# First attention: roots of two pairs together, ahead of the weight blocks, weights a pair sooner, maxima ahead of the next tokens

## What was changed

GpSimd waits for a pair's variances and, from the fourth pair on, for the gate's variances of the pair three before it, and takes all four roots in one pair of instructions, ahead of the low parts; the slots of `mv` and `rs` are laid out so that the four lie side by side (eight slots in place of six). ScalarE and GpSimd treat the weight quarters one pair sooner: three quarters of the first block before the loop, and those of block i + 1 in step i, in the order 0, 2, 3, 1. VectorE takes the maxima of a pair ahead of normalizing the next pair's tokens, and its own weight quarter before the sums. The third pair of x comes in by a transfer of its own. ScalarE's wait for the low part of the causal weights moves to the first exponentials of the encoders, and TensorE does eight fill products ahead of the first unit's shift.

```diff
@@ -252,6 +252,7 @@
                                     "gveps", "grstd", "g", "gm", "gmean"))
         mask_ready, neg_ready, g_sums, g_centred = a_m01, a_neg, a_sm, a_sn
+        ORDER = (0, 2, 3, 1)
         g_prod, g_log, g_fill, g_dve, g_exp, g_words, g_ready = (
             sem("g_" + n) for n in ("prod", "log", "fill", "dve", "exp", "words", "ready"))
@@ -333,6 +335,13 @@
         ctx_a = ((ctxb[:, 0, :], ctxb[:, 1, :]), (ctxc[:, :], ybo[:, 1, :]), (x1[:, :], x1b[:, :]))
         PAIRS = B // 2
+        LAST_GATES = {PAIRS - 3: 4, PAIRS - 2: 8, PAIRS - 1: 16}
+
+        def pair_slot(i):
+            return 4 * (i % 2)
+
+        def gate_slot(i):
+            return 4 * ((i + 1) % 2) + 2
 
         def gate_ps(i):
@@ -352,11 +361,12 @@
             sp.dma_start(ctx_a[1][1], ctx_d[:, 3 * D:4 * D]).then_inc(ctx_in[1][1], 16)
             sp.dma_start(stage[:, 2, :], w_d[:, 2 * QCH:3 * QCH]).then_inc(w_in[2], 16)
+            sp.dma_start(x[:, 4 * D:6 * D], x_d[:, 4 * D:6 * D]).then_inc(x_third, 16)
             sp.dma_start(stage[:, 3, :], w_d[:, 3 * QCH:4 * QCH]).then_inc(w_in[3], 16)
             sp.dma_start(ctx_a[2][0], ctx_d[:, 4 * D:5 * D]).then_inc(ctx_in[2][0], 16)
             sp.dma_start(ctx_a[2][1], ctx_d[:, 5 * D:6 * D]).then_inc(ctx_in[2][1], 16)
             sp.dma_start(kraw, kst_d).then_inc(kst_in, 16)
-            sp.dma_start(x[:, 4 * D:], x_d[:, 4 * D:]).then_inc(x_in2, 16)
+            sp.dma_start(x[:, 6 * D:], x_d[:, 6 * D:]).then_inc(x_in2, 16)
             sp.dma_start(idx_i[:, 0, :], ib_d).then_inc(idx_in, 16)
             sp.dma_start(idx_i[:, 1, :], it_d).then_inc(idx_in, 16)
@@ -365,8 +375,6 @@
             sp.dma_start(s12_bias, sv_d[:, 0:D].broadcast_to([128, D])).then_inc(sv_in, 16)
             sp.dma_start(s3_bias, sv_d[:, D:2 * D].broadcast_to([128, D])).then_inc(sv_in, 16)
-            sp.wait_ge(cst_ready, 1)
-
             def bias_rows(e):
                 sp.dma_start(vec[:, ds(e * V_EXP + 2 * D, V_EXP - 2 * D)],
@@ -385,15 +393,15 @@
             assert E == PAIRS // 2
             for i in range(PAIRS - 1):
+                if i == 1:
+                    sp.wait_ge(cst_ready, 1)
                 if i % 2 == 1:
                     bias_rows(i // 2)
-                next_quarter(i, 0)
-                next_quarter(i, 1)
+                for q in ORDER:
+                    next_quarter(i, q)
                 if i + 3 < PAIRS:
                     next_ctx(i, 0)
                     next_ctx(i, 1)
-                next_quarter(i, 2)
-                next_quarter(i, 3)
             bias_rows(E - 1)
             sp.wait_ge(a_s, B)
@@ -544,9 +552,12 @@
 
                 n = counts(i)
-                slot = 2 + 2 * (i % 2)
+                slot = gate_slot(i)
                 for j in range(2):
-                    pe.wait_ge(a_grstd, n[j])
+                    if i in LAST_GATES:
+                        pe.wait_ge(a_grstd, LAST_GATES[i])
+                    else:
+                        pe.wait_ge(a_rstd, 2 * (i + 4))
                     xb = (i * 2 + j) * D
                     for c in range(KC):
@@ -814,6 +825,10 @@
                 if encodes(f):
                     hidden(f, 0, *ex(-1))
+                if n < 0:
+                    for _ in range(8):
+                        mm(ps[:, 5, :], identb[:, :],
+                           identb[:, :].rearrange("p (o k) -> p o k", o=1).broadcast_to([128, 4, 128]), start=True, stop=True)
                 shift_transpose(m)
                 if attends(n):
@@ -1056,6 +1071,8 @@
             both_evict(0)
             mask_diagonals(1)
+            for q in ORDER[:3]:
+                weights_high(0, q)
             for i in range(PAIRS):
                 pair_exps(i)
@@ -1063,10 +1080,11 @@
                 if i + 2 < PAIRS:
                     mask_diagonals(i + 2)
-                weights_high(i, 0)
-                weights_high(i, 1)
-                weights_high(i, 2)
-                weights_high(i, 3)
+                if i == 0:
+                    weights_high(0, ORDER[3])
+                if i + 1 < PAIRS:
+                    for q in ORDER:
+                        weights_high(i + 1, q)
                 if i == 0:
                     act.wait_ge(kst_in, 16)
@@ -1087,8 +1105,6 @@
             copy(s12_hi, s12_raw).then_inc(sw_hi, 1)
             copy(s3_hi, s3_raw).then_inc(sw_hi, 1)
-            act.wait_ge(wc_ready, 1)
-
 
             def prep(k, n):
@@ -1109,6 +1125,8 @@
 
                 act.wait_ge(st_psum, u + 1)
+                if u == 0:
+                    act.wait_ge(wc_ready, 1)
                 for a, done in ((0, pT_a), (1, pT_b)):
                     A(pT[:, 8 * a:8 * a + 8, :].rearrange("p h q -> p (h q)"),
@@ -1284,8 +1302,13 @@
 
             def pair_stats(i):
+                slot = pair_slot(i)
                 for j in range(2):
-                    stats(tokens_of(i)[j], j, i * 2 + j, a_stats, a_var)
+                    nc.vector.memset(junk[:, 0:1], 0.0)
+                    nc.vector.bn_stats(st[:, j, :], tokens_of(i)[j]).then_inc(a_stats, 1)
+                    dve.wait_ge(a_stats, i * 2 + (j + 1))
+                    nc.vector.memset(junk[:, 1:2], 0.0)
+                    nc.vector.bn_aggr(mv[:, slot + j, :], st[:, j, :]).then_inc(a_var, 1)
 
             def pair_tokens(i):
@@ -1293,7 +1316,7 @@
                     if i > 0:
                         dve.wait_ge(a_T, i * 2 + (j - 1))
-                    normalized(ya[j][:, :], tokens_of(i)[j], j).then_inc(a_q, 1)
+                    normalized(ya[j][:, :], tokens_of(i)[j], pair_slot(i) + j).then_inc(a_q, 1)
 
             def masked_keys(c0, c1):
@@ -1342,7 +1365,7 @@
             def weights_quarter(i):
 
-                dve.wait_ge(w_hi_ready, i * 4 + OWN + 1)
+                dve.wait_ge(w_hi_ready, i * 4 + ORDER.index(OWN) + 1)
                 c0 = i * (4 * QCH) + OWN * QCH
                 tt(w_lo[:, c0:c0 + QCH], stage[:, OWN, :], w_hi[:, c0:c0 + QCH], ALU.subtract).then_inc(w_lo_quarter, 1)
@@ -1357,9 +1380,9 @@
             pair_stats(1)
             for i in range(PAIRS):
+                pair_maxima(i)
                 if i + 1 < PAIRS:
                     pair_tokens(i + 1)
-                pair_maxima(i)
                 if i == 0:
                     gate_centred()
@@ -1368,13 +1391,14 @@
                 if i > 0:
                     gate_stats(i - 1)
-                pair_sums(i)
                 if i + 2 < PAIRS:
                     if i == 0:
+                        dve.wait_ge(x_third, 16)
+                    if i == 1:
                         dve.wait_ge(x_in2, 16)
                     pair_stats(i + 2)
-                if i + 1 < PAIRS:
-                    weights_quarter(i)
+                weights_quarter(i)
+                pair_sums(i)
                 if i == 3:
                     dve.wait_ge(b1_hi, 1)
@@ -1389,10 +1413,9 @@
             stats(x[:, 0:D], 0, 0, y_stats, y_var)
             pair_x(PAIRS - 1)
-            dve.wait_ge(a_gveps, 2 * PAIRS - 4)
+            dve.wait_ge(a_gveps, LAST_GATES[PAIRS - 3])
             gate_stats(PAIRS - 1)
             gate_means(PAIRS - 3)
-            weights_quarter(PAIRS - 1)
             dve.wait_ge(y_rstd, 1)
             normalized(y[:, :], x[:, 0:D], 0).then_inc(y_ready, 1)
@@ -1960,47 +1983,52 @@
             pool.wait_ge(cst_in, 16)
 
-            def both(col):
-                return col.rearrange("p (a o) -> p a o", o=1).broadcast_to([128, 2, 1])
-
-            def pair_roots(i):
+            def both(col, n):
+                return col.rearrange("p (a o) -> p a o", o=1).broadcast_to([128, n, 1])
+
+            def pair_roots(i, with_gate):
+
                 pool.wait_ge(a_var, i * 2 + 2)
-                tt(rs[:, 0:2, :], mv[:, 0:2, 1:2], both(cst[:, C_EPS:C_EPS + 1]), ALU.add).then_inc(a_veps, 2)
+                n = 2
+                if with_gate:
+                    pool.wait_ge(a_gvar, (i - 3) * 2 + 2)
+                    n = 4
+                slots = slice(pair_slot(i), pair_slot(i) + n)
+                tt(rs[:, slots, :], mv[:, slots, 1:2], both(cst[:, C_EPS:C_EPS + 1], n), ALU.add).then_inc(a_veps, 2)
                 pool.wait_ge(a_veps, i * 2 + 2)
-                tt(rs[:, 0:2, :], rs[:, 0:2, :], both(halves), ALU.pow).then_inc(a_rstd, 2)
+                tt(rs[:, slots, :], rs[:, slots, :], both(halves, n), ALU.pow).then_inc(a_rstd, 2)
 
             def gate_roots(i):
+
                 pool.wait_ge(a_gvar, i * 2 + 2)
-                slot = 2 + 2 * (i % 2)
-                tt(rs[:, slot:slot + 2, :], mv[:, slot:slot + 2, 1:2], both(cst[:, C_EPS:C_EPS + 1]),
-                   ALU.add).then_inc(a_gveps, 2)
-                pool.wait_ge(a_gveps, i * 2 + 2)
-                tt(rs[:, slot:slot + 2, :], rs[:, slot:slot + 2, :], both(halves), ALU.pow).then_inc(a_grstd, 2)
+                slots = slice(gate_slot(i), gate_slot(i) + 2)
+                count = LAST_GATES[i] - LAST_GATES.get(i - 1, 0)
```

(30 more changed lines are left out.)

## What the kernel has to compute

```python
# x normalized per token, then, per batch:
scores = jnp.einsum('bqd,bkd->bqk', q, k) * SCALE
scores = jnp.where(mask == 0, NEG, scores)
probs = jax.nn.softmax(scores, axis=-1) * (1.0 / (1.0 - DROPOUT_P))
x = x + jnp.einsum('bqk,bkd->bqd', probs, v)        # k and v are the context
# layer norm of that x, its mean over the tokens, and the gate
gate_logits = x.mean(axis=1) @ gate_w.T + gate_b
_, top_idx = jax.lax.top_k(gate_logits, 2)
# four encoders: attention with 16 heads, ffn 256 -> 1024 -> 256, two layer norms
```

## Where the time went without the edit

| | us |
|---|---|
| time, median of 3 runs (784.28 to 785.91) | 785.7 |
| profiled execution, time | 787.21 |
| its span | 785.4 |
| TensorE busy | 717.4 (91%) |
| VectorE busy | 621.0 (79%) |
| ScalarE busy | 337.8 (43%) |
| GpSimd busy | 381.0 (49%) |

### One profiled run, no edit

One profiled execution on the slowest core, in us unless ns is written; L12 is line 12 of the kernel. 1 busy time (PEld: TensorE's weight loads), 2 busy tenths in 40 slices (PEclk: granted clock), 3 DMA queues, 4 the chain that ended last, 5 costly groups with the idle time before them and its releaser, 6 DMA issues.

```text
span 785.4 us, 29153 instructions
## 1 busy us (share of the span) xinstructions
PE 717.4 (91%) x11006; PEld 571.9 (73%) x11006; DVE 621.0 (79%) x1803; ACT 337.8 (43%) x711; POOL 381.0 (49%) x647
## 2 busy tenths in 40 slices
PE   5688759999999999999999999999989999997896
PEld 5566547888888888888888888888766666665684
DVE  4777655788888887978787878788889988997864
ACT  4665423434343434343434344443455555553310
POOL 1788833354454445453535353544434544546354
PEclk9886689999999999999999999999999999999798
DMA  8776600000000000000000000000122222322120
GB/s 289 235 235 221 208 1 3 3 3 3 3 3 3 3 3 3 3 3 3 3 3 3 3 4 3 3 10 16 35 64 69 88 83 83 115 89 69 34 76 7
DMA packets 24655, 40.98 MB, mean 52 GB/s; under 512 B 3855, under 2 KB 16793, under 8 KB 24267
## 3 DMA queue, kind: packets, MB, share of 16 engines
q1 hardware_dynamic: 23096, 37.13, 14.4%
q0 software_dynamic: 704, 1.71, 0.8%
q10 hardware_dynamic: 726, 0.30, 0.2%
HBM read 30.60 MB, written 8.91 MB: 50 GB/s over the span
## 4 chain that ended last, share of the span: by engine, by line
PE 70%; DVE 15%; issue 5%; POOL 5%; ACT 4%; DMA 0%; POOLq 0%; ACTq 0%; DVEq 0%
PE ps L490 7%; PE ps L484 7%; PE ps L492 6%; PE ps L491 6%; PE ps L687 6%; DVE mx L1499 5%; PE ps L629 4%; PE ps L705 4%; PE ps L743 4%; PE ps L745 4%; PE ps L744 3%; PE ps L631 3%; PE ps L630 2%; PE ps L741 2%; PE ps L621 2%
## 5 line engine op out<-in xcount | busy, mean ns | idle before, releaser
L1113 ACT ACTIVATE pT<-ps 128x1024 f32<-128x1024 f32 x96 | 93.1, 1021 | 123.7 <-PE ps L687 123.7
L1499 DVE TENSOR_REDUCE mx<-ps 128x16 f32<-128x2048 f32 x48 | 109.5, 2281 | 1.0 <-PE ps L648 1.0
L2049 POOL TENSOR_TENSOR y<-y,vec 128x256 f32<-128x256 f32 x32 | 23.2, 724 | 170.7 <-DVE y L1270 170.7
L743 PE MATMUL ps<-xh,w_hi 128*128 128x128 bf16 x512 | 99.4, 219 | 0.0
L744 PE MATMUL ps<-xl,w_hi 128*128 128x128 bf16 x512 | 99.3, 219 | 0.0
L745 PE MATMUL ps<-xh,w_lo 128*128 128x128 bf16 x512 | 99.2, 219 | 0.0
L1959 POOL TENSOR_TENSOR rs<-rs,cst 128x1 f32<-128x1 f32 x132 | 75.6, 573 | 10.3
L1957 POOL TENSOR_TENSOR rs<-mv,cst 128x1 f32<-128x1 f32 x132 | 29.7, 225 | 102.2 <-DVE mv L1267 96.1
L490 PE MATMUL ps<-w_hi,hh 128*128 x256 | 69.8, 273 | 0.0
L491 PE MATMUL ps<-w_hi,hl 128*128 x256 | 69.8, 273 | 0.0
L492 PE MATMUL ps<-w_lo,hh 128*128 x256 | 69.8, 273 | 0.0
(11 more groups left out here) (355 smaller groups left out, 2462.9 us busy)
## 6 DMA issues: line engine op xcount, KB each, us to landing
stage<-in_w SPq DMA_DIRECT2D x32, 384.0 KB, 3.7
vec<-in_vec SPq DMA_DIRECT2D x4, 896.0 KB, 5.8
vec<-in_tw SPq DMA_DIRECT2D x12, 256.0 KB, 3.0
ctxc<-in_ctx SPq DMA_DIRECT2D x19, 128.0 KB, 2.3
comb<-x SPq DMA_DIRECT2D x16, 128.0 KB, 1.7
comb<-x1b SPq DMA_DIRECT2D x16, 128.0 KB
out<-x SPq DMA_DIRECT2D x16, 128.0 KB, 2.1
ytok<-t SPq DMA_DIRECT2D x14, 128.0 KB, 1.8
```

The costliest lines, as they stand in the source:

```text
L743: mm(dst, w(w_hi, c, j), xh[:, c, :], start=False, stop=False)
L1113: A(pT[:, 8 * a:8 * a + 8, :].rearrange("p h q -> p (h q)"), ps[:, 2 * a:2 * a + 2, :].rearrange("p g k -> p (g k)"), ACT.Exp, scale=SCALE ...
L1499: nc.vector.tensor_reduce(mx[:, :], att.rearrange("p g s k -> p (g s) k"), AX.X, ALU.max, negate=True).then_inc(m_max, 1)
```

## Timing with the edit

Run time stayed within half a per cent, down by 0.38%.

The changed kernel takes 783.83 us (median of 8 runs, 782.2 to 785.4), the kernel before 786.03 us (median of 8 runs, 784.28 to 787.91). The ratio is 0.9962, with a 95% interval of 0.995 to 0.9974: 3.0 us less, between 2.0 and 3.9. (The ratio is not that of the two medians, which lie 2.2 us apart; each "us less" that stands beside a ratio is worked out from the ratio.) The forecast was 777.5 us with a range of 770 to 785, and 8 us less. The direction and the range held, the size did not.

What follows compares the result with a forecast made beforehand. It took the GpSimd detour to bound the first attention's step, with GpSimd, transfer and TensorE floors of 7.2, 7.1 and 7.5 us. Gains of 6 to 8 and 2 to 3, less 1 to 2: about 8 us, 777.5 us, range 770 to 785.

Steps and rivals of the forecast that it cites:

- The detour through GpSimd: First attention, mid-step: ScalarE rounds a weight block, GpSimd forms its low part, then takes next roots; 4.3 us leave the loop.
- 0.9 to 1.2 us less: First attention, per pair: step falls from 9.2 to 8.0 to 8.3 us, 6 to 8 us over six or seven steps.
- the floor for the transfers: First attention, weight transfers: 2.0 MB a pair takes 7.1 us at 283 GB/s, against 204 to 217 GB/s seen.
- 1 to 2 us for this: ScalarE, three blocks before the first exponentials and possible transfer waits ahead of evictions: 1 to 2 us lost.
- the strongest way named for the other side: First attention: TensorE's lower clock and transfers set cadence, ScalarE waits 0.5 us a pair; 789 us, chance of slower 0.11.
- the 9.2 us: First attention, maxima of the eight pairs, 13.7 to 78.2 us: seven steps of 9.2 us each before the change.
- the last pair's roots: End of first attention: these roots no longer wait for weight blocks; with fills before the encoder's first shift, 2 to 3 us.
- TensorE at the lower clock as a rival: First attention: TensorE, 7.5 us per step at clock 0.66, sets cadence with transfers; 789 us, chance of slower 0.11.

## Looking back

### Why the prediction was right in direction and wrong in size

**The main cause.** The forecast was 8 us less, and 3.0 us (2.0 to 3.9) were measured. The transfers of the encoder weights held back about 5 us. With the staged loads of seven of the eight weight blocks halved (192 KB fetched in place of 384 KB for each quarter, so that half of these weights is missing), the changed kernel took 779.13 us, ratio 0.9899 to the kernel before (0.988 to 0.9918), 7.9 us less, which is 5.0 us less than with full loads. In the old order the same halving was worth nothing (786.21 us, ratio 1.0001, 0.9988 to 1.0014). Behind the second row maximum of the encoder all profiled executions took 669.5 to 670.2 us, so what differs stands ahead of it. So the reordering took away the old limit of the step and met a new one. That the halved kernel lands on the forecast of 8 us is a coincidence: its gain is made up of other parts than the forecast's, as follows.

**The detour through GpSimd was named rightly, and it did go.** The forecast said that the next pair's roots stood behind weight quarters on GpSimd, 4.3 us in a step, and that the change takes them out. VectorE's waits for the roots fell from 10.2 to 1.9 us, and ScalarE's for the maxima from 22.7 to 0.5 us. The 4.3 us were the length of the way from the rounding of a block to the next tokens; VectorE's own wait for the roots was 1.5 us a pair (10.2 us in seven waits).

**The step that failed: "0.9 to 1.2 us less" per step, "over six or seven steps 6 to 8 us".** From the first exponential to the last there was no gain: the four profiled executions with the old order took 63.9, 64.0, 64.8 and 64.9 us (the 64.0 with halved loads), the three with the new order and full loads 62.7, 65.7 and 66.2 us. Two things went wrong in this step.

The first is the size. Steps between the exponentials of neighbouring pairs (us):

| | first step | five steps after it | last step | first exponential to first projection |
|---|---|---|---|---|
| old order, full loads (3 profiles) | 9.7 to 10.7 | 48.4 in each | 5.8 to 5.9 | 82.4 to 83.9 |
| old order, half loads | 9.7 | 48.4 | 5.9 | 81.8 |
| new order, full loads (3 profiles) | 11.7 to 12.5 | 43.1 to 46.1 | 7.8 to 8.3 | 78.4 to 82.6 |
| new order, half loads | 11.7 | 42.0 | 8.1 | 78.2 |

The steps in the middle got shorter by 0.7 us each on average with full loads and by 1.3 us with half loads. The forecast had taken the floor for the transfers at 283 GB/s, the rate of the first 20 us, 7.1 us per step. But each quarter has one staging buffer: its next transfer is issued only when both parts of the quarter are formed, and in the changed kernel's profile it then took a median of 5.4 us to land, where it had taken 3.7 (4.3 and 4.9 in the two other profiles of the new order). An estimate of this ring from the rows: two low parts of 1.0 us, 5.4 us to landing and 0.8 us of rounding are 8.2 us, before any queue. ScalarE waited 16.7 us for stage loads in place of 5.6 (12.9 and 18.5 in the two others), in a queue in which the next pair's exponentials stand right behind. The forecast allowed 1 to 2 us for this. The sign of this term was right and its size was not; it was also the mechanism of the strongest way named for the other side, "stands waiting for stage loads before each eviction", which the forecast priced at 0.5 us a pair. The 11.1 us more are 1.4 us a pair.

The second is the count. The seven steps were never alike: the 9.2 us were a mean of six steps of 9.8 us on average and a last one of 5.6. And in the changed kernel only the five in the middle gained; the first and the last step grew by 1.7 and 2.3 us on average. The half loads did not undo that (11.7 and 8.1 us), so the bytes of these transfers are not its cause. The order of the instructions offers one, which no run tested: the last pair's tokens are now normalized after the seventh pair's maximum (69.2 us behind 68.5), where they stood ahead of it (70.8 us ahead of 72.6), so that work moved into the last step.

The Trainium skill, "DMA: Bandwidth & Descriptors", Rules for kernel authors, advises to issue a transfer early and wait on its semaphore late. The trace agrees as far as it goes: ScalarE's waits for the staged loads grew from 5.6 to 16.7 us when the rounding moved one pair sooner. "Trainium Kernel Development and Optimization", Best Practices, in the same skill says to double-buffer for performance; that a second staging buffer per quarter would give the 5 us back was not tried.

**The stage as a whole gained about 2 us.** The forecast counted the last pair's roots, which no longer wait for weight blocks, with the fills at 2 to 3 us in all. From the last exponential to the first projection of the encoder the four profiles with the old order took 17.6, 17.8, 19.0 and 19.0 us, the four with the new one 15.7, 16.1, 16.4 and 16.4 us: 2.2 us less on average. But this marker moved too: counted from the seventh exponential it is 24.2 us on average in both orders. What does not depend on the place of a marker in between is the way from the first exponential to the first projection, with full loads 83.1 us on average in the old order and 80.9 in the new: 2.2 us less. The reordering without anything beside it took 784.1 us, ratio 0.9971 (0.9953 to 0.999), 2.3 us less.

**The two small edits gained about 1.8 us by the pair of traces.** They are the eight fill products ahead of the encoder's first shift and the later wait for the low part of the causal weights. Alone in the old kernel they brought it to 783.46 us, ratio 0.9968 (0.9949 to 0.9986), 2.5 us less. ScalarE's wait for the causal weights, which the forecast gave no term, was worth 0.8 us: from the first projection to the first row maximum 5.6 us with it and 4.8 us without. The fills were worth about 1 us: TensorE stood idle for 3.5 us before the first shift, and the granted clock in the 7.7 us behind it was 0.58, a mixture of 1.2 and 2.4 GHz; with eight products in the gap it was 0.77 over the 7.5 us behind the shift, and the transposed scores took 1.07 us in place of 1.89. From the first row maximum to the second it was 12.3 to 12.8 us in the three profiles without these fills and 10.6 to 11.8 us in the five with them. The fills alone measured 785.41 us, ratio 0.9987 (0.9967 to 1.0007), so their own gain is shown by the trace and not by the time. The Trainium skill, "TensorE: Matmul & The Clock Gate", What's actually happening, names two levels, 1.2 GHz for an array that was idle and 2.4 GHz for one that was busy. The trace agrees on the two levels: the eight fills of 512 columns took 1.90 us in the changed kernel, 0.24 us each, at a granted clock of 1.00, and the twelve of the same form ahead of the encoder took 5.27 us, 0.44 us each, at a granted clock of 0.51 (91.4 to 96.6 us).

**TensorE's own work was not the limit.** The forecast held TensorE at the lower clock as a rival, since TensorE is busy 16.4 of 20 us there at a granted clock of 0.66. Without the 18 fill products inside the pairs the changed kernel took 782.95 us, ratio 0.9955 against 0.9962: the same within the intervals. TensorE was then busy 12.4 of the 20 us from 60 to 80 us, and the five steps in the middle took 46.1 us, no less than with the fills.

**What stays open.** The reordering alone (2.3 us) and the two edits alone (2.5 us) add up to 4.8 us, and both together measured 3.0 us. The intervals allow sums from 1.9 to 7.7 us, so this is no contradiction, but how the 3.0 us divide is known only to about 1.5 us. Why the loop with the new order took 62.7 us in one profile and 65.7 us in another, with the same instructions, was not found out; ScalarE's waits for staged weights differed by 3.8 us between these two, 12.9 and 16.7, and the median landing by 1.1 us, 4.3 and 5.4. With full loads the quicker of these two reached the first projection at 92.2 us, as early as the kernel with half loads (92.4), so the 5 us rest on the times of many runs and not on one profile. What sets the step when the loads are halved was not tested either; GpSimd was busy 18 of the 20 us from 60 to 80 us there, which makes it the nearest candidate.

### What to carry to other kernels

When a wait is taken out of a loop, price the next one by the ring it belongs to and not by the bytes: transfer, rounding, low part, next issue, with the time to landing as measured, and ask which engine's queue stands behind that wait. A rate read elsewhere in the kernel is no floor for a ring with a single buffer. Halving a load in both the old and the new order tells in two runs whether transfers set the step before, after, or both. And a reordering moves its own markers: take the steps one by one and not as a mean over the loop, leave out the first and the last, and measure the whole stage between points that lie outside what was reordered.

### What the runs showed of the hardware

- With the same instructions up to the first projection, it began at 96.9 us in one profiled execution and at 92.2 us in another. The time of a stage in a single profile is uncertain here by as much as 4.7 us, and whole runs of one kernel spread by over 3 us (782.2 to 785.4).
- The median time to landing of a 384 KB load was 3.6 to 3.7 us in the three profiles of the old order, with 217 to 237 GB/s from 60 to 80 us, and 4.3, 4.9 and 5.4 us in those of the new one, with 277, 236 and 267 GB/s: the landing takes longer in the new order, but not in step with the rate. Loads of half the size took 2.6 us in the new order and 2.4 us in the old.
- An instruction that takes the root of four columns (128x4) took 1.01 us on GpSimd and one of two columns (128x2) 0.71 us. Joining the two pairs of roots so saved 0.4 us of these per step; the addition ahead of them took 0.57 us on average for four columns and 0.25 and 0.30 us for two, which saved nothing.
